# Shared experts on high and low parts of their operands, and the attention's raw weights loaded in two pieces

**Profile.** How to read it: one execution, slowest core, us unless ns; L and a number is a source line. 1 busy time by engine, 2 the same in 40 slices (tenths; PEclk the granted TensorE clock), 3 DMA queues, 4 the chain that set the end, 5 groups by cost and what they waited for, 6 DMA issues and landing times.

```text
span 766.2 us, 16679 instructions
## 1 busy us (share of the span) xinstructions
PE 701.5 (92%) x5418; PEld 618.4 (81%) x5419; DVE 617.0 (81%) x1243; ACT 438.8 (57%) x1159; POOL 415.6 (54%) x360
## 2 busy tenths in 40 slices
PE   5898897989999876999999999999999999999983
PEld 5786786989888875888888888888888888888873
DVE  7378886765476766898998998998998998998994
ACT  3511122555444446777767767767767767767760
POOL 3100023777400006777767777777777777777760
PEclk9999999999999999999999999999999999999997
DMA  8703301789999941211212212212212212212211
GB/s 280 289 1 101 127 25 45 253 276 346 359 333 303 300 176 35 60 54 56 77 50 72 77 48 69 76 48 69 76 48 69 76 48 69 76 48 69 76 62 49
DMA packets 55137, 91.32 MB, mean 119 GB/s; under 512 B 8976, under 2 KB 34320, under 8 KB 54832
## 3 DMA queue, kind: packets, MB, share of 16 engines
q1 hardware_dynamic: 37696, 56.51, 23.0%
q0 software_dynamic: 6144, 16.79, 7.3%
q10 hardware_dynamic: 11248, 17.41, 6.2%
HBM read 69.57 MB, written 21.10 MB: 118 GB/s over the span
## 4 chain that ended last, share of the span: by engine, by line
PE 35%; DVE 18%; issue 9%; POOL 9%; ACT 7%; DMA 2%; DVEq 1%; POOLq 0%; ACTq 0%
POOL x_in L338 4%; DVE w_lo L1446 4%; PE ps_y L836 4%; PE ps_t L1254 3%; PE ps_gu L825 3%; PE ps_s L1187 3%; DMA x_in<-xn_rows,token_of 2%; PE ps_s L1189 2%; PE ps_s L1188 2%; DVE q_norm L1426 2%; POOL pair_lo L1516 2%; PE ps_q L1188 2%; PE ps_q L1187 2%; PE ps_q L1189 2%; PE ps_acc L1294 2%
## 5 line engine op out<-in xcount | busy, mean ns | idle before, releaser
L1516 POOL TENSOR_TENSOR pair_lo<-pair_f,pair_hi 128x512 fp32r<-128x512 f32 x64 | 89.7, 1402 | 68.5 <-ACT pair_hi L1359 68.5
L338 POOL DMA_INDIRECT x_in<-xn_rows,token_of x64 | 64.7, 1011 | 104.8 <-DVE token_of L707 85.7
L1446 DVE TENSOR_TENSOR w_lo<-w_f,w_hi 128x1024 fp32r<-128x1024 f32 x64 | 114.2, 1784 | 4.0 <-ACT w_hi L1337 4.0
L1329 ACT ACTIVATE w_f<-ps_s 128x1024 f32<-128x1024 f32 x64 | 65.7, 1026 | 89.9 <-PE ps_s L1189 89.8
L1528 POOL TENSOR_TENSOR q_scale<-q_var,minus_half 128x4 f32<-128x4 f32 x64 | 75.5, 1180 | 28.0 <-DVE q_var L1465 26.5
L913 DVE TENSOR_TENSOR he<-ps_gu,gate_e 64x256 f32<-64x256 f32 x128 | 54.6, 427 | 41.1 <-ACT gate_e L855 39.3
L1513 POOL TENSOR_TENSOR pair_f<-w_f 128x512 f32<-128x512 f32 x64 | 83.3, 1302 | 4.1 <-ACT w_f L1329 2.3
L1187 PE MATMUL ps_q<-wa_hi,xs_hi 128*128 128x256 f32 x256 | 76.4, 299 | 0.0
L1453 DVE TENSOR_TENSOR ot_lo<-ot_f,ot_hi 128x512 fp32r<-128x512 f32 x64 | 74.7, 1168 | 1.4 <-ACT ot_hi L1353 1.4
L1502 POOL DMA_INDIRECT sh_raw<-slot_y,slots x64 | 68.8, 1074 | 12.5 <-issue 12.5
L1294 PE MATMUL ps_acc<-wa_hi,ot_hi 128*128 128x256 f32 x256 | 72.3, 282 | 2.9 <-DVE ot_lo L1453 2.9
(11 more groups left out here) (228 smaller groups left out, 2104.8 us busy)
## 6 DMA issues: line engine op xcount, KB each, us to landing
we<-w_expert SPq DMA_DIRECT2D x118, 192.0 KB, 4.1
slot_y<-y_out ACTq DMA_DIRECT2D x64, 256.0 KB, 4.3
rec_b<-rec_line SPq DMA_DIRECT2D x64, 256.0 KB, 3.2
wa_raw<-w_attn SPq DMA_DIRECT2D x1, 4352.0 KB, 14.0
x_sb<-x SPq DMA_DIRECT2D x8, 256.0 KB, 6.4
xn_rows<-x_sb SPq DMA_DIRECT2D x2, 1024.0 KB, 5.4
x_back<-x SPq DMA_DIRECT2D x8, 256.0 KB, 3.6
out<-result SPq DMA_DIRECT2D x16, 128.0 KB, 2.8
```

What stands on the lines that cost most here:

```text
L338: nc.gpsimd.indirect_dma_start(x_in[:, j % XBUF, k, :], None, xn_rows, bass.IndirectOffsetOnAxis(token_of[:, 2 * j + k:2 * j + k + 1], 0)) ...
L1446: nc.vector.tensor_tensor(w_lo[:, i, :, :], w_f[:, :, :], w_hi[:, i, :, :].bitcast(F32), ALU.subtract).then_inc(w_lo_ready, 1)
L1516: nc.gpsimd.tensor_tensor(pair_lo[:, :], pair_f[:, :], pair_hi[:, :].bitcast(F32), ALU.subtract).then_inc(pair_lo_ready, 1)
```

**Timings so far.**

| | before |
|---|---|
| time, median of 3 runs | 770.24 us (769.52 to 774.29) |
| the profiled execution's own time | 768.04 us |
| its span in the trace | 766.2 us |
| TensorE busy | 701.5 us, 92% |
| VectorE busy | 617.0 us, 81% |
| ScalarE busy | 438.8 us, 57% |
| GpSimd busy | 415.6 us, 54% |
| bytes moved | 91.32 MB |

**Task.**

```python
x = L0_attn_x
xn = _layernorm(x, axis=-1)
s = _L0_attn_ref(xn, ...)
g = _silu(_L0_ffn_ref(xn, ...))
x = x + s * g

# in _L0_ffn_ref, for the routed experts (64, top 4 of each token):
out = jnp.einsum('enf,efd->nd', hw, Wd)
# the shared experts, Sg and Su (2, 256, 256), Sd (2, 256, 256):
for i in range(Sg.shape[0]):
    sh = jax.nn.silu(flat @ Sg[i]) * (flat @ Su[i])
    out = out + sh @ Sd[i]
```

**Change tried.** The shared weights, the normalised activations and the hidden rows are each split into a high part (a ScalarE copy to float32r) and a low part (a GpSimd subtraction: value minus high part). Each f32 product of gate, up and down becomes three float32r products (high by high, high by low, low by high). There are six weight parts of 128x512, eight of xs_parts and sixteen of the hidden rows. The low weights lie in the place of the raw ones. The first five row gathers, which GpSimd issues, are spread between the last four of its hidden steps. Room is made by loading only 3,264 of the 8,704 columns of the attention's raw weights in the first stage (wa_more); the other 5,440 columns (2.8 MB) are loaded into wa_raw at the start of the second stage, ahead of the expert weights of pair 11.

In the diff, the semaphores of the x loads and of the ring's weight loads, which are merged into one list without another change, are left out. sh_cols(i) is the i-th 512 columns, hid_of(a, s) the two quarters of step s.

```diff
--- before.py
+++ after.py
@@ -93,6 +93,9 @@
+        with ExitStack() as in_place:
+            sh_lo = sbuf(in_place, "sh_lo", [P, WS], F32R)
         sh_raw = sbuf(whole, "sh_raw", [P, WS])
@@ -103,9 +106,20 @@
+        XS = 2 * 2 * KC * N
+        with ExitStack() as for_shared:
+            xs_parts = sbuf(for_shared, "xs_parts", [P, 2, 2, KC, N], F32R)
+            sbuf(for_shared, "other_room", [P, WA - XS])
+            sh_hi = sbuf(for_shared, "sh_hi", [P, WS], F32R)
+            hid_hi = sbuf(for_shared, "hid_hi", [P, 2, SHC // P, N], F32R)
+            HELD = -(-(WS + 2 * (SHC // P) * N) // (WA // TILES)) * (WA // TILES)
+            assert HELD < WA
         with ExitStack() as before_split:
             room = sbuf(before_split, "room", [P, WA])
-            wa_raw = sbuf(before_split, "wa_raw", [P, WA])
+            wa_raw = sbuf(before_split, "wa_raw", [P, HELD])
+            wa_more = sbuf(before_split, "wa_more", [P, WA - HELD])
         wa_hi = sbuf(attention, "wa_hi", [P, WA], F32R)
@@ -128,7 +142,7 @@
                 at[0] -= cols
-                assert at[0] >= 0
+                assert at[0] >= XS
                 return room[:, at[0]:at[0] + cols]
@@ -148,7 +162,9 @@
         gate_s = sbuf(prep, "gate_s", [P, 2, 2 * N])
-        hid_t = sbuf(prep, "hid_t", [P, 2, SHC // P, N])
+        with ExitStack() as in_place:
+            hid_t = sbuf(in_place, "hid_t", [P, 2, SHC // P, N])
+        hid_lo = sbuf(prep, "hid_lo", [P, 2, SHC // P, N], F32R)
         before_b = sbuf(prep, "before_b", [P, TILES + 1, E], BF16)
...
@@ -290,6 +312,14 @@
         CONSTS = 11
+        SH_PARTS = 6
+        assert SH_PARTS * SHC == WS
+        def sh_cols(i):
+            return slice(i * SHC, (i + 1) * SHC)
+        def hid_of(a, s):
+            return a[:, (s // 2) % 2, 2 * (s % 2):2 * (s % 2) + 2, :]
...
@@ -342,7 +372,7 @@
 ...
@@ -351,7 +381,7 @@
                 sp.wait_ge(sh_loaded, 16)
-                sp.dma_start(wa_raw[:, :], w_attn).then_inc(wa_loaded, 16)
+                sp.dma_start(wa_more[:, :], w_attn[:, HELD:WA]).then_inc(wa_loaded, 16)
                 sp.wait_ge(owners_kept, 1)
@@ -383,6 +413,16 @@
                         nc.scalar.activation(raw_logits[:, of_batch(b - 1, TT), :], ps_logits[1 - i], ACT.Copy).then_inc(logits_copied, 1)
+                    if b in (4, 5):
+                        xs_high(b - 4)
+                    if b >= 6:
+                        act.wait_ge(sh_loaded, 16)
+                        for part_no in (2 * (b - 6), 2 * (b - 6) + 1):
+                            nc.scalar.activation(sh_hi[:, sh_cols(part_no)], sh_raw[:, sh_cols(part_no)], ACT.Copy).then_inc(sh_hi_ready, 1)
+                def xs_high(b):
+                    act.wait_ge(xn_kept, b + 1)
+                    nc.scalar.activation(xs_parts[:, b % 2, 0, :, :], xn_t[:, :, of_batch(b, N)], ACT.Copy).then_inc(xp_hi_ready, 1)
                 batches(step, 1)
@@ -404,6 +444,12 @@
                         nc.scalar.activation(gate_s[:, s % 2, :].rearrange("p (h n) -> p h n", h=2), ps_sg[s % 2][:, :, :], ACT.Silu).then_inc(sgate_ready, 1)
+                        if s >= 2 and s % 2 == 0 and s // 2 + 1 < B:
+                            act.wait_ge(su_done, s)
+                            xs_high(s // 2 + 1)
+                    if 1 <= s <= STEPS:
+                        act.wait_ge(shid_ready, s)
+                        nc.scalar.activation(hid_of(hid_hi, s - 1), hid_of(hid_t, s - 1), ACT.Copy).then_inc(hid_hi_ready, 1)
                     if s >= 3 and s % 2:
@@ -421,11 +467,37 @@
+                def xs_low(b):
+                    pool.wait_ge(xp_hi_ready, b + 1)
+                    nc.gpsimd.tensor_tensor(xs_parts[:, b % 2, 1, :, :], xn_t[:, :, of_batch(b, N)], xs_parts[:, b % 2, 0, :, :].bitcast(F32), ALU.subtract).then_inc(xp_lo_ready, 1)
+                def sh_low(part_no):
+                    cols = sh_cols(part_no)
+                    pool.wait_ge(sh_hi_ready, part_no + 1)
+                    nc.gpsimd.tensor_tensor(sh_lo[:, cols], sh_raw[:, cols], sh_hi[:, cols].bitcast(F32), ALU.subtract).then_inc(sh_lo_ready, 1)
+                def hid_low(s):
+                    pool.wait_ge(hid_hi_ready, s + 1)
+                    nc.gpsimd.tensor_tensor(hid_of(hid_lo, s), hid_of(hid_t, s), hid_of(hid_hi, s).bitcast(F32), ALU.subtract).then_inc(hid_lo_ready, 1)
+                xs_low(0)
+                for part_no in range(4):
+                    sh_low(part_no)
+                xs_low(1)
+                for part_no in range(4, SH_PARTS):
+                    sh_low(part_no)
                 pool.wait_ge(var_ready, B + 1)
                 nc.gpsimd.tensor_tensor(again[:, :], var_again[:, :], half_row[:, :], ALU.pow)
-                pool.wait_ge(tokens_kept, 1)
-                for j in range(XBUF):
-                    load_rows(j)
+                for s in range(STEPS):
+                    if s % 2 == 1 and 2 <= (s + 3) // 2 < B:
+                        xs_low((s + 3) // 2)
+                    hid_low(s)
+                    if s == STEPS - 4:
+                        pool.wait_ge(tokens_kept, 1)
+                    for j in {STEPS - 4: (0,), STEPS - 3: (1,), STEPS - 2: (2, 3), STEPS - 1: (4,)}.get(s, ()):
+                        load_rows(j)
@@ -457,27 +529,38 @@
+                def three(dst, l_hi, l_lo, r_hi, r_lo, first, last):
+                    nc.tensor.matmul(dst, l_hi, r_hi, start=first, stop=False)
+                    nc.tensor.matmul(dst, l_hi, r_lo, start=False, stop=False)
+                    return nc.tensor.matmul(dst, l_lo, r_hi, start=False, stop=last)
...
                     if s == 0:
-                        pe.wait_ge(sh_loaded, 16)
+                        pe.wait_ge(sh_lo_ready, 2)
                         pe.wait_ge(logits_copied, B)
+                    if half == 0:
+                        pe.wait_ge(xp_lo_ready, b + 1)
                     if s >= 2:
...
                             at = c * SHC + (2 * half + q) * P
-                            last = nc.tensor.matmul(ps_sg[s % 2][:, q, :], sh_raw[:, at:at + P], xn_t[:, c, of_batch(b, N)], start=(c == 0), stop=(c == KC - 1))
+                            last = three(ps_sg[s % 2][:, q, :], sh_hi[:, at:at + P], sh_lo[:, at:at + P],
+                                         xs_parts[:, b % 2, 0, c, :], xs_parts[:, b % 2, 1, c, :], c == 0, c == KC - 1)
                     last.then_inc(sg_done, 1)
...
                     b, half = s // 2, s % 2
+                    if s == 0:
+                        pe.wait_ge(sh_lo_ready, 4)
                     if s >= 1:
...
                             at = (KC + c) * SHC + (2 * half + q) * P
-                            last = nc.tensor.matmul(ps_su[:, q, :], sh_raw[:, at:at + P], xn_t[:, c, of_batch(b, N)], start=(c == 0), stop=(c == KC - 1))
+                            last = three(ps_su[:, q, :], sh_hi[:, at:at + P], sh_lo[:, at:at + P],
+                                         xs_parts[:, b % 2, 0, c, :], xs_parts[:, b % 2, 1, c, :], c == 0, c == KC - 1)
                     last.then_inc(su_done, 1)
@@ -485,13 +568,16 @@
                 def down(g):
-                    pe.wait_ge(shid_ready, 2 * g + 2)
+                    pe.wait_ge(hid_lo_ready, 2 * g + 2)
+                    if g == 0:
+                        pe.wait_ge(sh_lo_ready, SH_PARTS)
                     if g >= 1:
...
                             at = 2 * KC * SHC + h * D
-                            last = nc.tensor.matmul(ps_sy[:, t, :], hid_t[:, g % 2, h, t * P:(t + 1) * P], sh_raw[:, at:at + D], start=(h == 0), stop=(h == SH - 1))
+                            last = three(ps_sy[:, t, :], hid_hi[:, g % 2, h, t * P:(t + 1) * P], hid_lo[:, g % 2, h, t * P:(t + 1) * P],
+                                         sh_hi[:, at:at + D], sh_lo[:, at:at + D], h == 0, h == SH - 1)
                     last.then_inc(sy_done, 1)
...
@@ -792,7 +878,11 @@
+        def raw_part(j):
+            return wa_raw[:, wa_cols(j)] if j * WSTEP < HELD else wa_more[:, j * WSTEP - HELD:(j + 1) * WSTEP - HELD]
         def experts_sync(sp):
+            sp.dma_start(wa_raw[:, :], w_attn[:, 0:HELD]).then_inc(wa_loaded, 16)
             for d in range(FIRST, DUOS):
...
@@ -859,9 +949,9 @@
                 if d == DUOS - HALF:
-                    act.wait_ge(wa_loaded, 16)
+                    act.wait_ge(wa_loaded, 32)
                 for j in wa_steps(d):
-                    nc.scalar.activation(wa_hi[:, wa_cols(j)], wa_raw[:, wa_cols(j)], ACT.Copy).then_inc(wa_hi_ready, 1)
+                    nc.scalar.activation(wa_hi[:, wa_cols(j)], raw_part(j), ACT.Copy).then_inc(wa_hi_ready, 1)
                 if d == HALF + 4:
@@ -920,7 +1010,7 @@
                     dve.wait_ge(wa_hi_ready, j + 1)
-                    nc.vector.tensor_tensor(wa_lo[:, wa_cols(j)], wa_raw[:, wa_cols(j)], wa_hi[:, wa_cols(j)].bitcast(F32), ALU.subtract).then_inc(wa_lo_ready, 1)
```

(22 more changed lines are left out.)

**Estimate beforehand.** From 80 to 100 us TensorE was taken to bound the shared experts, VectorE close behind. Gains of -7 and -3 us against +3, +3, +1 and +2 us summed to -1 us: 769 us, range 758 to 782 us.

**After the run.** New time over old: 1.0287, so slower.

The kernel after takes 794.58 us (median of 4 runs, 790.05 to 799.21) against 770.32 us before in the same comparison (769.52 to 774.29). The ratio is 1.0287, with a 95% interval of 1.024 to 1.0335: slower by 2.9%. The profiled execution took 798.32 us, with a span of 796.5 us.

The account below looks back on a forecast made before the run.

Parts of the forecast that it names:

- a gain of 10 us on TensorE: First stage: of 17.5 us TensorE gives up, -7 us counted where VectorE awaits up products and -3 us in the tail.
- +3 us for a later start: Before the first gate products: three GpSimd subtractions stand ahead and the router's chain hangs on them, +3 us.
- +3 us for VectorE and GpSimd in each other's way: VectorE work where 30 us of GpSimd overlap it: 1168 ns against 691 ns per instruction, estimated at +3 us.
- +1 us for the waits of the downs: Shared experts' downs: each waits for VectorE, ScalarE and GpSimd in a row, +1 us in sum where not hidden.
- +2 us for the moved weight load: Behind the barrier, where gathers set the pace: 2.8 MB of raw weights, near 9 us of traffic, counted as +2 us.
- three float32r products cost 0.35 us against 0.44 us for one in f32: Shared experts' products on TensorE: 0.09 us saved for each of 192 products, 17.5 us in all.
- I count -7 us there and -3 us in the tail: -7 us where VectorE waits 10.5 us for up products, -3 us after the token table, where TensorE alone was the limit.
- each of eight downs waits 3 us: Strongest other side: downs wait for xs_low and hid_low on GpSimd, load delays gathers 5 us; 782 us; over 1% slower 0.25.

**Why the prediction was wrong.**

The forecast was 769 us, no change, with a range to 782 us; the measured time is 794.58 us. The forecast added up a gain of 10 us on TensorE, +3 us for a later start, +3 us for VectorE and GpSimd in each other's way, +1 us for the waits of the downs (the shared experts' last products), and +2 us for the moved weight load.

**The main cause.** The change is slower because it gives GpSimd 30 subtractions of 128x512 that hold VectorE, and because the low parts of the hidden rows come late for the downs that need them. They cost 1.4% and 1.3% of the time, each figure uncertain by more than half a percent. Replacing the subtractions by powers of 1.0 us, which read and write only 128x4 (so that the low parts are left out of the result), brought the ratio to the kernel before from 1.0287 to 1.0147; putting the hidden parts first in the queues of ScalarE and GpSimd brought it to 1.0155; both together brought it to 1.0015. And the subtractions alone, added to the kernel before with nobody reading their results, took 797.07 us, a ratio of 1.0332. The steps that failed are the two small terms, +3 us for the contention and +1 us for the downs, which measured some 11 and some 10 us, and the gain of 10 us, which didn't reach the end.

**TensorE's saving: there in each product, absent from the end.** The forecast said that three float32r products cost 0.35 us against 0.44 us for one in f32, 17.5 us in sum (192 products at 0.09 us are 17.3). At full clock they follow each other after 0.12 us, so 0.36 us for three. But of this nothing reached the end: even with powers in place of the subtractions and the hidden parts first, the kernel takes as long as before (ratio 1.0015, 0.9969 to 1.0061). The step that failed is "I count -7 us there and -3 us in the tail": 7 us while the router runs, 3 us behind the table of tokens. In one execution of that kernel the stretch from the router's first addition to the table of places takes 39.2 us in place of 42.4, and the next, to the table of tokens, 30.6 in place of 32.2 us. But the router's first addition comes 5.3 us later, and the last stretch takes 27.7 us in place of 24.8: VectorE reaches the last hidden product at 127.69 us (before: 127.26), the last down waits 6.2 us for the parts of it, and its first products are 0.21 us apart, at the lower level of the clock. From 27 us to the end of the first stage the granted clock is 0.87 in that kernel, where it is 0.98 in the kernel before. VectorE's chain carries much of the stage: with 30 subtractions added to the kernel before, VectorE's work there took 17.6 us longer (98.7 in place of 81.1 us) and the first stage 23.1 us, with TensorE's products unchanged.

**The contention: mechanism seen, kind and size wrong.** The forecast took from the attention that a VectorE subtraction takes 1168 ns beside a busy GpSimd, against 691 ns for a product of the same size beside a resting one, and counted +3 us for 30 us of overlap. That is this term mis-sized: it measured some 11 us, by the ratios and by VectorE's busy time alike (from 27 us to the end of the first stage the same 264 instructions took 92.5 us in place of 81.1, and 81.1 us again with powers). The mean of 1168 ns hides that an instruction of VectorE isn't slowed in proportion to its own work but held until GpSimd's subtraction ends. For the long instructions that is little: four additions of 128x1024 took 1.45 us in the mean where they took 1.22. For the many short ones of the router it is a multiple: 1.34 us for one of 0.24 us in the kernel after, and 4.36 us for one of 0.19 us under five subtractions in a row. The two durations were also of different kinds, since the 691 ns belong to a product that reads PSUM, which in these traces keeps its time in either case (689 ns in the kernel after).
The Trainium skill has the rule, in "SBUF — State Buffer", section "Who interferes with whom": a VectorE instruction with two inputs in the on-chip memory and a GpSimd instruction that reads that memory contend, and so do a VectorE instruction in one of its two-port modes and GpSimd; the side that is late is blocked for the whole instruction of the other. These traces agree: the 4.36 us (two inputs), the 1.34 us (16-bit tensor_scalar), the unchanged 0.69 us of the product from PSUM, and the unchanged 0.18 us of a reduction under a subtraction.

**The waits of the downs.** The forecast counted +1 us where the chain VectorE, ScalarE, GpSimd isn't hidden, and named "each of eight downs waits 3 us" as the strongest way to the other side. That way is what happened: the downs wait 19.0 us in six pauses, of up to 7.0 us, and the order of the queues alone was worth 1.3%, some 10 us. The forecast priced this way at 782 us, the top of its range. Its own figures say more: eight times 3 us in place of 1 us, and 3 us more for the load, give 769 + 23 + 3 = 795 us. That this is near the measured time is luck, since only some 10 us came by this way. What makes the parts late is the queues: the high part of the hidden rows stands on ScalarE behind the silu of the next step, which waits for the next gate product, and their low part stands on GpSimd behind the low part of the next activations or behind row gathers. The last down shows the gathers' share; in the timeline of the kernel after, on ScalarE and GpSimd:

```profile
149.65 0.63 ACT L452 ACTIVATE hid_hi<-hid_t 128x512 fp32r<-128x512 f32 x1 [0.56 <-DVE hid_t L706]
...
150.10 0.96 POOL L368 DMA_INDIRECT x_in<-xn_rows,token_of  x1
...
153.86 0.94 POOL L368 DMA_INDIRECT x_in<-xn_rows,token_of  x1 [0.30 <-issue]
...
154.82 1.27 POOL L482 TENSOR_TENSOR hid_lo<-hid_t,hid_hi 128x512 fp32r<-128x512 f32 x1
```

The high part is there at 150.28 us, and four gathers keep the subtraction back until 154.82 us. TensorE goes on at 156.15 us after 6.95 us of rest, and its first products are 0.2 us apart or more.

**TensorE's clock.** The forecast left it out. From 80 to 100 us the granted clock is 0.79 where it was 0.94 before, and from 30 to 50 us it is 0.66 in the kernel after. With idle products added in TensorE's pauses it was 1.00 there and 0.96 from 88 to 126 us, and the kernel still took 789.90 us, a ratio of 1.0236 (1.0187 to 1.0286). The clock also fell, from 0.98 to 0.89 in the mean from 27 us to the end of the first stage, when only the 30 subtractions were added to the kernel before and TensorE's products stayed as they were. So the lower clock goes with the pauses and is hardly the main cause; what it costs by itself stays open, since the added idle products have a price of their own.

**The late start.** Counted as +3 us, because three subtractions stand ahead of the first gate product, it measured 7.1 us in the profiled execution (the router's first addition at 40.25 in place of 33.17 us). The reason given was not what happened there. The first gate product comes at 29.63 us in place of 26.01 us, and it follows the last of the router's small products without a pause (before, then after):

```profile
25.39 0.56 PE L457 MATMUL ps_small<-x_sum,w_sb 128*128 128x8 f32 x4
26.01 1.97 PE L470 MATMUL ps_sg<-xn_t,sh_raw 128*128 128x256 f32 x8
...
29.05 0.56 PE L529 MATMUL ps_small<-x_sum,w_sb 128*128 128x8 f32 x4
29.63 0.36 PE L533 MATMUL ps_sg<-xs_parts,sh_hi 128*128 128x256 f32 x1
```

Half of the 7.1 us is there before the shared experts begin. Ahead of this point eight products of 64 columns take 1.81 us at first and 1.00 us later, although the granted clock reads 1.00 throughout. This step came near 21 us in the execution of the kernel before and near 27 us in that of the kernel after. In the execution with idle products it came near 16 us, and the first gate product at 24.44 us, ahead of the first idle product. So how much of this half is the change and how much the spread between executions stays open. The other half comes behind it: the router's next products wait 1.97 us for ScalarE in place of 0.58 us, and from 35 to 40 us the granted clock is 0.50. What the start costs in the median of several runs is not shown.

**The moved weight load.** Counted as +2 us. With it alone the kernel before took 774.45 us against 773.81 us, a ratio of 1.0013 (0.9982 to 1.0044); 2 us lies inside this interval, and so does nothing at all.

**What to carry to other kernels.**

Before work goes to an idle GpSimd, look at which VectorE instructions it will meet. Here those with two operands in the on-chip memory waited for the end of the GpSimd subtraction, and so did tensor_scalar instructions and casts with one operand, in 16 and in 32 bits; a reduction and a product from PSUM did not. Many short ones on a critical chain lose most, and the profile books the loss as VectorE's busy time: compare that time for the same instructions before and after. When a split adds a step on each of two engines between a producer and its consumer, place these steps in their queues ahead of anything that waits for later work. And a saving on the engine that looks full is worth only as much as the chain of the next engine lets through: here a saving of some 17 us of TensorE by the forecast's count was worth nothing that could be measured.

**What the hardware showed that was not expected.**

GpSimd subtractions that follow each other back to back can keep VectorE out for more than one of them: with 30 of them added to the kernel before, a 0.19 us subtraction on VectorE took 4.36 us and ended only after the last of five, at 34.26 us, with GpSimd's run ending at 34.21 us. It isn't always so: under two subtractions from 84.84 to 87.34 us a tensor_scalar ended at 86.16 us, between them, and the cast behind it at 87.40 us. What decides between the two isn't shown. A power of 128x4 keeps GpSimd busy for 1.0 us, nearly as long as a subtraction of 128x512 (1.26 to 1.30 us), and VectorE hardly feels it (81.1 us of work in the first stage from 27 us on, as before, with GpSimd busy for 41.54 us); so the busy time of GpSimd alone doesn't say what it does to VectorE. And thirty subtractions of 128x512, 38 us of GpSimd's time at 1.28 us each, whose results nobody read, cost a kernel of 774 us a full 3.3%.
